# Modulation and gate rows computed inside layer 0, gates spread ahead of the first norm's turn

### Which function is being tuned?

```python
# layer 0: 8 heads of 16, queries = keys = values, masked
q = xt @ Wq.T
logits = (scale * q @ q.T * cmask + (1 - cmask) * NEG) * rmask
x = x + (softmax(logits) @ q @ Wo.T).T
# layer 1: 16 heads of 128, dim 256
shift1, scale1, gate1, shift2, scale2, gate2 = split(temb @ ada_w + ada_b, 6)
x1 = ln(x) * (1 + scale1) + shift1
q, k, v = split(x1 @ qkv_w + qkv_b)
y = x + gate1 * (softmax(q @ k.T * DH**-0.5) @ v @ out_w + out_b)
x2 = ln(y) * (1 + scale2) + shift2
y = y + gate2 * (gelu(x2 @ ffn_w1 + ffn_b1) @ ffn_w2 + ffn_b2)
return x + y
```

### What was edited?

The gate rows' bias is added by GpSimd and no longer by four products. The first two row groups are made in layer 0, in place of filler, into other PSUM banks, and copied by ScalarE between the value columns and the exponentials. The modulation rows are turned in layer 0 too. After layer 0's projection TensorE spreads the gates, runs two filler products and turns the halves; ScalarE copies the gates ahead of its modulated half. The second part of `ada` and the bias rows are loaded earlier. One filler product fewer stands behind the second norm's turns. The square root stays on ScalarE.

```diff
--- before.py
+++ after.py
@@ -60,7 +60,7 @@
 SPLIT_MB = MB - 2
 
 
-FIRST_BUSY, LN_BUSY = 6, (3, 3)
+FIRST_BUSY, LN_BUSY = 6, (3, 2)
 
 
 X_IN, W_REP, ROLES = 0, T, T + TILES * P
@@ -177,7 +177,7 @@
 
         bank_z, bank_values, bank_warm = banks[4:6], banks[6], banks[7]
         bank_out0, bank_sums, bank_context = banks[0], (banks[1], banks[3]), (banks[2], banks[4])
-        bank_rows, bank_mod, bank_gates = (banks[6], banks[3], banks[6]), (banks[6], banks[5]), [banks[i] for i in (3, 5, 7, 2)]
+        bank_rows, bank_mod, bank_gates = (banks[1], banks[6], banks[6]), (banks[5], banks[5]), [banks[i] for i in (3, 5, 7, 2)]
 
         bank_x1 = (banks[4], banks[1])
         bank_qk = (banks[6], banks[1])
@@ -257,12 +257,12 @@
             sp.dma_start(tab[:, :], table).then_inc(s("ld_table"), 16)
             sp.wait_ge(s("ld_front"), 16)
             load_ada(0)
+            load_ada(1)
             sp.dma_start(w_o[:, :, :, :], wo_t).then_inc(s("ld_w_o"), 16)
+            sp.dma_start(row_b[:, :, :].rearrange("p a n -> p (a n)"), rows).then_inc(s("ld_rows"), 16)
             load_qk(0)
-            load_ada(1)
             load_qk(1)
             load_chunk("v", 0)
-            sp.dma_start(row_b[:, :, :].rearrange("p a n -> p (a n)"), rows).then_inc(s("ld_rows"), 16)
             load_chunk("o", 0)
             load_qk(2)
             load_chunk("v", 1)
@@ -319,7 +319,10 @@
 
 
 
+            pool.wait_ge(s("ld_rows"), 16)
             pool.wait_ge(s("rows_read"), 2)
+            pool.tensor_tensor(gate_rows[:, 0, :], gate_rows[:, 0, :], row_b[:, 0, :], ALU.add).then_inc(s("gate_bias_rows"), 1)
+            pool.wait_ge(s("gate_bias_rows"), 1)
             pool.tensor_tensor(gate_rows[:, 1, :], gate_rows[:, 0, :], row_b[:, 1, :], ALU.mult).then_inc(s("gate_bias_rows"), 1)
 
             def wv_low(g):
@@ -414,6 +417,8 @@
             def scores_kq(g):
 
                 pe.wait_ge(s("left_with_max"), g + 1)
+
+                pe.wait_ge(s("rows_read"), g + 1)
                 for k in range(2):
                     for j in range(TILE_HEADS):
                         o = HEAD_ROWS * j
@@ -423,36 +428,31 @@
                         if k == 1:
                             mm.then_inc(s("scores_k"), 1)
 
-            def rows_of(part, last=True):
+            def rows_of(part):
+
 
                 if part == 0:
                     pe.wait_ge(s("temb_wide"), 1)
+                if part < 2:
+                    pe.wait_ge(s("row_max"), (2, 7)[part])
                 pe.wait_ge(s(f"ld_ada{part}"), 16)
                 for k in range(KT):
                     for j in range(ROWS):
                         mm = pe.matmul(bank_rows[part][ROW * j:ROW * (j + 1), 0:P], temb_wide[:, k, :],
-                                       ada[:, part, k, j * P:(j + 1) * P], start=(k == 0), stop=(last and k == KT - 1))
-                if last:
-                    mm.then_inc(s("rows"), 1)
-
-            def gate_rows_of():
-
-                rows_of(1, last=False)
-                pe.wait_ge(s("ld_rows"), 16)
-                for j in range(ROWS):
-                    mm = pe.matmul(bank_rows[1][ROW * j:ROW * (j + 1), 0:P], ones[ROW * j:ROW * j + 1, 0:ROW],
-                                   row_b[ROW * j:ROW * j + 1, 0, :], start=False, stop=True)
+                                       ada[:, part, k, j * P:(j + 1) * P], start=(k == 0), stop=(k == KT - 1))
                 mm.then_inc(s("rows"), 1)
 
             def turn_modulation(l):
 
+                if l == 0:
+                    pe.wait_ge(s("row_max"), 6)
                 pe.wait_ge(s("rows_read"), 1 if l == 0 else 3)
                 pe.transpose(bank_mod[l][:, 0:P], mod_rows[:, l, :], ident[:, :]).then_inc(s("modulation_turned"), 1)
 
             def spread():
 
                 pe.wait_ge(s("rows_read"), 2)
-                pe.wait_ge(s("gate_bias_rows"), 1)
+                pe.wait_ge(s("gate_bias_rows"), 2)
                 for a in range(2):
                     for j in range(ROWS):
                         mm = pe.matmul(bank_gates[j][:, a * P:(a + 1) * P], ones[ROW * j:ROW * j + 1, :],
@@ -507,12 +507,14 @@
             values()
             scores_qk(0)
             scores_qk(1)
-            for h in range(TILE_HEADS - 1):
-                busy_after(h + 1, banks[h], (2, 2, 1)[h])
+            busy_after(1, banks[0], 2)
+            rows_of(0)
+            busy_after(3, banks[2], 2)
             max_rows(0)
-            keep_busy(2, banks[1])
+            keep_busy(2, banks[3])
             scores_kq(0)
-            busy_after(TILE_HEADS + 2, banks[TILE_HEADS + 1])
+            turn_modulation(0)
+            rows_of(1)
             max_rows(1)
             add_input()
             scores_kq(1)
@@ -522,13 +524,9 @@
             context(1)
             project(0)
             project(1)
-            rows_of(0)
-            gate_rows_of()
-            turn_modulation(0)
-            keep_busy(1, bank_warm)
-            pe.wait_ge(s("modulation"), 1)
+            spread()
+            keep_busy(2, bank_qk[0])
             ln_turn(pe, 0, bank_x1)
-            spread()
 
 
             def project_qk(p):
@@ -703,35 +701,35 @@
                         last = act.activation(v_cols[:, k, :, half, 16 * half:16 * half + 16], v[:, k, :, :], ACT.Copy)
                 last.then_inc(s("value_columns"), 1)
 
+            def read_rows(part, dst):
+                act.wait_ge(s("rows"), part + 1)
+                act.activation(dst, bank_rows[part][:, 0:P], ACT.Copy).then_inc(s("rows_read"), 1)
+
             value_columns()
-            for h in range(TILE_HEADS):
-                exponentials(h)
+            read_rows(0, mod_rows[:, 0, :])
+            exponentials(0)
+            exponentials(1)
+            read_rows(1, gate_rows[:, 0, :])
+            exponentials(2)
+            exponentials(3)
             for k in range(2):
                 act.wait_ge(s("scores_k"), NH0)
                 act.activation(exp0[:, TILE_HEADS:NH0, k, :], psum[:, TILE_HEADS:NH0, k * T:(k + 1) * T], ACT.Exp)\
                    .then_inc(s("exps"), 1)
 
-
-
-            def read_rows(part, dst):
-                act.wait_ge(s("rows"), part + 1)
-                act.activation(dst, bank_rows[part][:, 0:P], ACT.Copy).then_inc(s("rows_read"), 1)
 
             act.activation(warm[:, 2:3], ones[:, 0:1], ACT.Sqrt)
             for k in range(KT):
                 act.wait_ge(s("ld_v0"), 16)
                 act.activation(wv_h[:, 0, k, :], wv[:, 0, k, :], ACT.Copy).then_inc(s("wv_high"), 1)
             ln_deviation(act, 0)
-            read_rows(0, mod_rows[:, 0, :])
-            read_rows(1, gate_rows[:, 0, :])
-            ln_modulate_act(act, 0, 0, bank_x1, x1)
-
-            act.wait_ge(s("ln_normal0"), KT)
-            act.activation(xm[:, :], bank_out0[:, 0:T], ACT.Copy).then_inc(s("layer0_kept"), 1)
             act.wait_ge(s("spread"), 1)
             for j in range(ROWS):
                 act.activation(gate_bc[:, j // 2, j % 2 * P:(j % 2 + 1) * P], bank_gates[j][:, 0:P], ACT.Copy)\
                    .then_inc(s("gates"), 1)
+            ln_modulate_act(act, 0, 0, bank_x1, x1)
+            act.wait_ge(s("ln_normal0"), KT)
+            act.activation(xm[:, :], bank_out0[:, 0:T], ACT.Copy).then_inc(s("layer0_kept"), 1)
             act.activation(warm[:, 0:1], ones[:, 0:1], ACT.Exp)
 
             def softmax_exp(p):
@@ -865,13 +863,13 @@
             left_with_max(0)
             for h in range(TILE_HEADS + 1, NH0):
                 row_max(h)
+            modulation(0)
             left_with_max(1)
             divide(0)
             divide(1)
 
             ln_moments(dve, 0, bank_out0[:, 0:T], s("projected"), 2)
             ln_normal(dve, 0, bank_out0)
-            modulation(0)
             ln_modulate_dve(dve, 0, 1, bank_x1, x1)
             def qk_biased(p):
                 dve.wait_ge(s("qk_products"), p + 1)
```

### Where does the old version spend its time?

The page is one execution under the profiler, slowest core; times in us unless marked ns, Lnnn a source line. Parts: engine busy times, 40 slices in busy tenths (PEclk is TensorE's granted clock), DMA queues, the critical chain, the costliest instruction groups (busy, mean ns, idle before and its releaser), DMA issues.

```text
span 72.8 us, 1777 instructions; the slowest of 8 cores (71.9 to 72.8 us)
## 1 busy us (share of the span) xinstructions
PE 67.7 (93%) x686; PEld 58.8 (81%) x686; DVE 33.1 (45%) x84; ACT 41.0 (56%) x112; POOL 33.3 (46%) x42
## 2 busy tenths in 40 slices
PE   5998999999989799999999999999999997999950
PEld 5887666689758798989989998999797875889930
DVE  0026999227575585343525252444425028457220
ACT  6234003779647954878817774896548735773400
POOL 5660000000019999961999992009999700300000
PEclk9999999999999999999999999999999999999999
DMA  0719998999999996898978779792000000000002
GB/s 0 236 19 278 304 253 252 308 305 330 279 340 351 320 333 266 155 320 259 241 239 261 286 189 360 209 333 99 0 0 9 0 0 0 0 0 0 0 0 72
DMA packets 3751, 13.11 MB, mean 180 GB/s; under 512 B 416, under 2 KB 800, under 8 KB 3488
## 3 DMA queue, kind: packets, MB, share of 16 engines
q1 hardware_dynamic: 3744, 13.02, 57.5%
HBM read 12.88 MB, written 0.13 MB: 179 GB/s over the span
## 4 chain that ended last, share of the span: by engine, by line
PE 87%; DVE 6%; issue 2%; ACT 1%; DVEq 0%; ACTq 0%
PE psum L541 17%; PE psum L606 10%; PE psum L370 6%; PE psum L597 5%; PE psum L576 5%; PE psum L468 5%; PE psum L194 4%; PE psum L657 4%; PE psum L196 4%; PE psum L195 4%; PE psum L420 3%; PE psum L552 3%; PE psum L399 3%; PE psum L585 3%; PE psum L376 2%
## 5 line engine op out<-in xcount | busy, mean ns | idle before, releaser
L541 PE MATMUL psum<-x,wqk 128*128 128x128 f32 x112 | 13.7, 275 | 0.0
L328 POOL TENSOR_TENSOR wv_l<-wv,wv_h 128x512 fp32r<-128x512 f32 x8 | 10.1, 1279 | 7.0 <-ACT wv_h L757 7.0
L541 PEld LDWEIGHTS psum<-x,wqk 128*128 128x128 f32 x112 | 13.1, 192 | 0.0
L335 POOL TENSOR_TENSOR wo<-wo,gate_bc 128x512 f32<-128x512 f32 x8 | 10.3, 1308 | 0.0
L743 ACT ACTIVATE prob<-psum,nmax 128x128 f32<-128x128 f32 x16 | 5.7, 365 | 5.3 <-DVE nmax L889 5.3
L606 PE MATMUL psum<-wo,at 128*128 128x256 f32 x32 | 8.1, 380 | 0.0
L889 DVE TENSOR_REDUCE nmax<-psum 128x2 f32<-128x256 f32 x8 | 3.4, 424 | 10.0 <-PE psum L576 10.0
L323 POOL TENSOR_TENSOR gate_rows<-gate_rows,row_b 128x128 f32<-128x128 f32 x1 | 0.5, 454 | 16.0 <-ACT gate_rows L718 16.0
L370 PE MATMUL psum<-const-float32-1.0 128*128 128x128 f32 x36 | 6.8, 332 | 0.8 <-PEq L1001 0.8
L370 PEld LDWEIGHTS psum<-const-float32-1.0 128*128 128x128 f32 x36 | 5.9, 241 | 1.3 <-issue 1.1
L882 DVE SCALAR_TENSOR_TENSOR qk<-psum,qk_b 128x512 f32<-128x512 f32 x8 | 5.5, 692 | 2.5 <-PE psum L541 1.6
(11 more groups left out here) (118 smaller groups left out, 130.8 us busy)
## 6 DMA issues: line engine op xcount, KB each, us to landing
wqk<-w_qk_dram SPq DMA_DIRECT2D x8, 512.0 KB, 8.3
wv<-w_v_dram SPq DMA_DIRECT2D x4, 512.0 KB, 13.0
wo<-w_out_dram SPq DMA_DIRECT2D x4, 512.0 KB, 9.7
exp<-w_dram SPq DMA_DIRECT2D x2, 1024.0 KB, 7.0
ada<-ada_w_dram SPq DMA_DIRECT2D x3, 512.0 KB, 8.6
head<-front_dram SPq DMA_DIRECT2D x1, 258.0 KB, 2.9
w_o<-wo_t_dram SPq DMA_DIRECT2D x1, 256.0 KB, 5.5
tab<-table_dram SPq DMA_DIRECT2D x1, 163.0 KB, 2.9
```

The costliest lines, as they stand in the source:

```text
L328: pool.tensor_tensor(wv_l[:, g % V_RING, k, :], wv[:, g % V_RAW, k, :], wv_h[:, g % V_RING, k, :].bitcast(F32), ALU.subtract)\
L335: pool.tensor_tensor(wo[:, g, two, :], wo[:, g, two, :], gate_bc[:, 0, :].unsqueeze(1).to_broadcast([P, 2, DIM]), ALU.mult)\
L541: mm = pe.matmul(bank_qk[p % 2][:, w * D:(w + 1) * D], wqk[:, p, k, w, :], x1[:, k, :], start=(k == 0), stop=(k == KT - 1))
```

### How long did it take before?

| what | before |
|---|---|
| median of 3 runs | 74.65 us (74.62 to 74.77) |
| the profiled execution: its time / span of its slowest core | 74.55 us / 72.8 us |
| busy of the span: PE, DVE, ACT, POOL | 67.7, 33.1, 41.0, 33.3 us |
| chain that ended last | PE 87%, DVE 6%, issue 2%, ACT 1% |
| granted TensorE clock | full in all slices, 1.0 on all cores |
| DMA, rate in 8 to 12 us | 278 GB/s |
| `ada` loads, 512 KB each | 8.6 us from issue to landing (median of three) |
| first query/key product (L552) | starts at 22.91 us |

### What was predicted before the run?

The prediction took TensorE to bound the kernel (67.7 of 72.8 us). Its terms, 0.48 + 0.15 - 0.05 = 0.6 us, took 74.65 to 74.05 us, range 73.75 to 74.5.

### Did it help?

Run time went up by 1.7%.

The changed kernel takes 76.29 us (median of 10 runs, 75.46 to 77.01) against 74.63 us of the kernel before (10 runs, 74.29 to 75.75): a ratio of 1.0166, 95% interval 1.0116 to 1.0217. It is slower by 1.7%; 74.05 us had been forecast. The ratio leaves out executions in which one die lags the other, as some do here because their cores lost clock; the medians of all runs stand at 1.022.

What follows compares the result with a forecast made beforehand.

Steps and rivals of the forecast that it cites:

- The turns can start 0.43 us earlier, the first query/key product 0.45 to 0.5: First norm, before layer 1: turns start at about 21.45 instead of 21.88, first query/key product about 22.4 instead of 22.91.
- Layer 1 is dense on TensorE and moves up whole: Layer 1, after the first norm: the 0.45 to 0.5 us gained ahead of it carries through in full.
- Fit into gaps; cost 0 to 0.1 us: Added ScalarE copy (0.3 us) and VectorE column (0.15 us) fit gaps; layer 0 gate rows (0.54 us) replace 0.71 us filler.
- the risk: Layer 0: second modulation load lands after 13.5 us, TensorE stalls over 1 us, time 75.1 us; slower overall given 0.07.
- A third less filler at the second norm gives 0.1 to 0.2 us: Second norm: filler ran from 62.49 to 63.3 with VectorE's half ready at 62.92; cutting a third gains 0.1 to 0.2 us.

### Why was the prediction wrong?

The forecast was 74.05 us, 0.6 us faster; measured are 76.29 us, 1.7 us slower. The main cause is TensorE's clock: on nearly half of the cores (43 of 96 core spans) it falls from 2.4 to 1.2 GHz ahead of or in the first query/key product of layer 1, and the slowest core was one of these in all 12 recorded executions. The 16 passes take about 3.5 us there instead of 2.0, and from the first norm to the result such a core needs 1.54 us more (49.69 against 48.15 us, cores 0 and 3 of one execution). With two more filler products ahead of the turns and two behind them, and nothing else changed, the clock stayed up and the kernel took 74.94 us. On the same chip the changed kernel took 76.13 and the kernel before 74.67, so the filler takes back 1.19 of the 1.46 us.

Point by point:

- "The turns can start 0.43 us earlier, the first query/key product 0.45 to 0.5": right in its mechanism, a little less in size. From the first normalised half to the product it went from 1.88 to 1.49 us, 0.39 less. From that half to the result it went from 48.59 to 48.15 us (core 3 of each kernel), 0.44 less.
- "Layer 1 is dense on TensorE and moves up whole": this step failed. It took the clock for granted, since the trace of the kernel before shows it full throughout. Ahead of layer 1 the kernel before was 90% busy. The change took 20 products out of that stretch (16 with 128 rows and 32 columns of the array, four with one row) and left it 70% busy, a third of that with one-row spreading products. One-row products do not hold the clock: with 12 passes of them in the gaps in place of full ones, TensorE was busy for 2.81 of 3.06 us, and seven of eight cores lost the clock, at 77.97 us. So the work that seemed free to move had, by this reading, also held the clock. Whether the products of 32 columns count for as much as full ones was not tested. The Trainium skill ("TensorE: Matmul & The Clock Gate", section on the HAM clock gate) says that a monitor sets the clock to full or half by how busy TensorE has been recently, and that its phase to the program is free. The trace agrees on the levels, 1.00 and 0.50, and has cores that keep the clock beside cores that lose it in one execution. The busy share of the records is not what decided: the run with one-row products was at 92%, the changed kernel at 70%, and the first lost the clock more often.
- "Fit into gaps; cost 0 to 0.1 us": true of ScalarE's copy and VectorE's column, and the gate rows found their load there, though their products took 0.64 us and not 0.54. It missed that TensorE can run out of instructions. TensorE paused 0.2 to 1.3 us in layer 0's sums and context on five of eight cores in one execution and on one of eight in another. This was absent when only the order of the loads was changed. It moved by exactly 12 products when 12 were taken out ahead of it, and each time TensorE went on 1.2 to 1.6 us after a packet of its instructions had landed. The weight loads kept the DMA engines busy all that while (a share of 1.0 between 9 and 17 us). The Trainium skill ("Runtime: NRT & Kernel Launch", "Instruction fetch mechanics") has instructions fetched in blocks of 256 while the one before runs, mostly hidden. The trace agrees on the 256, the distance between the two places where TensorE paused, and not on the hiding: the fetch cost up to 1.6 us. Why a packet comes late on some cores was not isolated. A part of core 4's late start, 0.67 us, was a wait for the first modulation load, not for the second, which the forecast had named as the risk.
- "A third less filler at the second norm gives 0.1 to 0.2 us": 0.01 us. The term was mis-sized; ScalarE's half, not the filler, sets when the second four passes can go.

With the clock held the balance is 0.4 us won on a typical core and about as much or more lost on the slowest by the pause and the load wait: 74.94 against 74.67 us, a ratio of 1.004 (0.9999 to 1.0081). That the two are the whole of this remainder is argued from the traces, not isolated.

### What carries over to other kernels?

Before real products are moved out of a wait, count what they did for the clock: the work just ahead of a dense stretch is part of that stretch, and its place must be taken by full-array work, not by products of one row. A stretch that shows full clock in one profile tells nothing of how near it is to losing it; after a change look at the granted clock of every core, as the slowest core decides. When products are moved across the instruction stream, look for pauses put down to "issue" at the same count of passes on several cores, and for the instruction packets in the DMA records ahead of them.

### What did the runs show of the hardware that was not expected?

- Products of one row of the array left TensorE 92% busy in the records (2.81 of 3.06 us), and its clock still fell; the same number of full products (2.84 of 2.87 us) kept it.
- A lost clock costs little more than the passes it covers: the 16 query/key passes took 1.52 us longer (3.54 against 2.02), the whole way from the first norm to the result 1.54 us.
- TensorE stood still for up to 1.6 us at a fixed count of passes (216), until 1.2 to 1.6 us after a 16 KB packet of instructions had landed. Fewer products ahead made this worse, as the packet came later.
- On one chip the kernel before shows about 0.877 as mean clock on pairs of cores, with a time of 80.98 us. In the profile of the run with only the loads reordered, on the same chip, the granted clock goes to 0.81, a level between the two above, after a third of the span (clock by slice, tenths):

```profile
PEclk9999999999999988888888888888888888888888
```

On that same chip the changed kernel with filler kept the clock in all four executions (75.1 us). Nothing run here tells why.
